# A semaphore of their own for three weight loads, and an earlier product of the weights' means

## The chip, the cores and the metric

The kernel runs on one core of a Trainium2 chip. The metric is the device time of one execution in microseconds (us). Before the change the median of three runs is 353.03 us (352.5 to 353.75).

The engines are named as the profile names them: PE is TensorE's matmul, PEld its weight load, DVE is VectorE, ACT is ScalarE, POOL is GpSimd, and SP is SyncE, which issues most of the DMAs.

## The reference

The kernel computes one block of an audio tower on x of 32 x 256 x 128, all in float32:

```
h = conv(x)        # 7 taps: for each tap k, tanh(x[last 250] @ w_k) * x shifted by k, summed over k
n = layernorm(h)   # no scale, no shift
q, k, v = n @ Wq + bq, n @ Wk + bk, n @ Wv + bv
h = h + n + softmax(mask(q k^T), over the queries) / sqrt(128) @ v
n = layernorm(h)
e = argmax(n @ Wg + bg)             # one of 8 experts for each token
h = h + n + relu(n @ W1[e] + b1[e]) @ W2[e] + b2[e]
```

## The kernel before

There are two parts. Part 1 goes over 16 groups of two batch rows: seven convolution taps (a product on PE, a tanh on ACT, a multiplication with the shifted x on DVE), the sum of the taps on POOL and DVE, the first layer norm, attention, the choice of the expert, and a scatter of the rows to a DRAM table in the order of the experts. Part 2 goes over tiles of 128 rows of that table, each with one expert's weights, and scatters the results to the output.

Every engine has an order of work written out by hand: in each, a function `step` is called for s from -2 on, and each call issues the pieces of several groups at different lags. There is no planner; the engines meet only at semaphores.

The change is in the preparation at the start, which runs inside the first steps. The query, key and value weights are not used as they are: their columns' means are taken out, the biases are folded in, and query and key weights are multiplied into one matrix `qk_s`. The pieces, in order:

- SP issues the loads at once: the taps, x of groups 0 and 1, then the query, key and gate weights (`w_in`), the value weights (`wv_s`), and the four biases (`b_in` for query and key, `bv_s`, `bg_s`). All eight of the last raise `weights_in` by 16 each (lines 392 to 396). Behind them stand x of groups 2 and 3, each waiting for the transposes of the group two before it, and then the expert weights.
- `weight_means` on PE (lines 1209 to 1215) multiplies `w_in` by a constant matrix into a PSUM bank. It stands between tap 2 and the transposes of x of group 1 (`turn_x`); behind those come taps 3 to 6 of group 0.
- `centre_weights` on DVE (lines 812 to 820) subtracts the means from `w_in` into `w_c` (line 816), then adds the scaled query and key biases into `qk_w` (line 819). It stands between the multiplications of tap 1 and tap 2 of group 0.
- `scale_values_weights` on ACT (lines 691 to 695) scales `wv_s` and `bv_s`. It stands behind the copy of x of group 1.
- `turn_weights`, `fold_weights` and what follows them make `qk_s` and the value weights, over the next two steps.

A tap has one of three PSUM banks (`conv_bank`): tap k waits until the multiplication of tap k - 3 has read its bank (lines 1144 to 1146), so tap 5 of group 0 waits for the multiplication of tap 2. POOL adds the multiplied taps: its first sum of a group (`sum_tap`, line 534) waits for the multiplication of tap 1. A product of float32 is two passes on PE, and the profile counts both.

Of the kernel before, what the change touches and what calls it, by code (L numbers as in the profile page):

```python
# [54 lines left out]
def audio_tower(nc, x, tok_w, wk, bk, wq, bq, wv, bv, w1, b1, w2, b2, wg, bg, out):  # L55
    B, TX, D = x.shape
    TAPS = tok_w.shape[2]
    L = TX - TAPS + 1
    E, _, H = w1.shape
    N = B * L  # L60
    PER = 2
# [31 lines left out]
    with ctx:  # L93
        def sb(name, shape, dt=FP32):
            return ctx.enter_context(nc.sbuf_tensor(name, shape, dt))
# [4 lines left out]
        def sem(name):  # L100
            return ctx.enter_context(nc.semaphore(name))
# [9 lines left out]
        w_in = sb("w_in", [128, 2 * D + E])  # L111
# [3 lines left out]
        wv_s = sb("wv_s", [128, D])  # L115
# [108 lines left out]
            return bank[0:HALF, 0:n * 128].rearrange("p (j c) -> p j c", c=128)  # L224

        taps_in = sem("taps_in")
        weights_in = sem("weights_in")
        values_scaled = sem("values_scaled")
        late_in = sem("late_in")
# [155 lines left out]
        @block.sync  # L385
        def _(sp):

            sp.dma_start(tokw_raw[:, :], tok_w.rearrange("d c k -> d (c k)")).then_inc(taps_in, 16)
            for g in range(2):
                sp.dma_start(x_in[:, g], x_rows[g * PER * TX:(g + 1) * PER * TX, :]  # L390
                             .rearrange("(j p) c -> p j c", p=128)).then_inc(x_loaded[g], 16)
            for dst, src in ((w_in[:, 0:D], wq), (w_in[:, D:2 * D], wk), (w_in[:, 2 * D:], wg), (wv_s[:, :], wv)):
                sp.dma_start(dst, src).then_inc(weights_in, 16)
            for dst, src in ((b_in[:, 0:D], bq), (b_in[:, D:2 * D], bk), (bv_s[:, :], bv)):
                sp.dma_start(dst, src.rearrange("(a n) -> a n", a=1).to_broadcast((128, D))).then_inc(weights_in, 16)
            sp.dma_start(bg_s[:, :], bg.rearrange("(a n) -> a n", a=1).to_broadcast((128, E))).then_inc(weights_in, 16)

            def load_x(g):
                sp.wait_ge(x_turned, g.count(1, -1))
                sp.dma_start(x_in[:, g.of(2)], x_rows[bass.ds(g.count(PER * TX), PER * TX), :]  # L400
                             .rearrange("(j p) c -> p j c", p=128)).then_inc(x_loaded[g.of(2)], 16)

            for g in range(2, 4):
                load_x(Turn(0, 2, g))

            sp.dma_start(w1_s[:, :, :], w1.rearrange("e d h -> d e h")).then_inc(late_in, 16)
            for n in range(HC):
                sp.dma_start(w2_s[:, :, n, :], w2[:, n * 128:(n + 1) * 128, :].rearrange("e p d -> p e d"))\
                  .then_inc(late_in, 16)
            sp.dma_start(b1_s[:, :, :].rearrange("p e h -> p (e h)"),  # L410
                         b1.rearrange("(a e) h -> a (e h)", a=1).to_broadcast((128, E * H))).then_inc(late_in, 16)
            sp.dma_start(b2_s[:, :, :], b2.unsqueeze(0).to_broadcast((128, E, D))).then_inc(late_in, 16)

            sp.wait_ge(padding_made, 2)
            sp.dma_start(routed[PADDING:PADDING + 128, :], padding_rows[:, :]).then_inc(padding_out, 16)

            with sp.Fori(2, GROUPS // 2) as i:
                for c in range(2):
                    load_x(Turn(i, 2, c))

            rows_at = Column(sp, 0, PADDING)

            def load_slot(j):
                if j.at_least(RING):

                    sp.wait_ge(done_out[j.of(OUTS)], (j + -RING).uses(OUTS, 16, 16))
                at = rows_at.of(j)
                sp.dma_start(tl[:, j.of(RING)], routed[bass.ds(at, 128), :]).then_inc(slot_loaded[j.of(RING)], 16)  # L430


            sp.wait_ge(table_ready, 1)
            for n in range(2):
                sp.wait_ge(routed_out[n], 16 * TILES * len(range(n, EARLY_GROUPS, 2)))
            for j in range(EARLY - 4):
                load_slot(Turn(0, RING, j))


            sp.wait_ge(ends_ready, 1)  # L440
            ends = [sp.alloc_register(f"end{e}") for e in range(E)]
            sp.load(ends, row_end[0:1, 0:E])
            for e in range(E):
                end = sp.snap(ends[e], donate=True, min_val=e * REGION, max_val=e * REGION + N)
                sp.dma_start(routed[bass.ds(end, 128), :], padding_rows[:, :]).then_inc(padding_out, 16)
            for j in range(EARLY - 4, EARLY):
                load_slot(Turn(0, RING, j))


            sp.wait_ge(table_ready, 2)  # L450
            sp.wait_ge(padding_out, 16 * (E + 1))
            for n in range(2):
                sp.wait_ge(routed_out[n], 16 * TILES * GROUPS // 2)
            for j in range(EARLY, SLOTS):
                load_slot(Turn(0, RING, j))
# [150 lines left out]
        def _(act):  # L606
            for n in range(2):
                act.wait_ge(tokw_turned, n + 1)
                src = conv_bank[n][:, :].rearrange("p (k d) -> p k d", d=D)
# [80 lines left out]

            def scale_values_weights():

                act.wait_ge(weights_in, 16 * 8)
                act.activation(wv_g[:, 0:D], wv_s[:, :], ACT.Copy, scale=READ_SCALE).then_inc(values_scaled, 1)
                act.activation(bv_g[:, 0:D], bv_s[:, :], ACT.Copy, scale=READ_SCALE).then_inc(values_scaled, 1)

# [29 lines left out]
            def step(t, s):  # L726
                if in_groups(s, -1):
                    copy_xT(t + 1)
                if s == 0:
                    scale_values_weights()  # L730
# [37 lines left out]
        def _(dve):  # L768
# [43 lines left out]
            def centre_weights():  # L812


                dve.wait_ge(fold_means, 1)
                dve.tensor_tensor(w_c[:, :], w_in[:, :], fold[0][:, 0:2 * D + E], ALU.subtract)\
                    .then_inc(fold_centred, 1)
                dve.wait_ge(fold_centred, 1)
                dve.scalar_tensor_tensor(qk_w[:, :], b_in[:, :], 1.0 / D, w_c[:, 0:2 * D], ALU.mult, ALU.add)\
                    .then_inc(fold_centred, 1)  # L820

# [207 lines left out]
            def step(t, s):  # L1029
# [8 lines left out]
                if s == 1:  # L1038
                    centre_weights()
# [70 lines left out]
        def _(pe):  # L1110
# [98 lines left out]
            def weight_means():  # L1209


                pe.wait_ge(consts_made, CONSTS)
                pe.wait_ge(weights_in, 16 * 8)
                pe.matmul(fold[0][:, 0:2 * D + E], mean_s[:, :], w_in[:, :], start=True, stop=True)\
                    .then_inc(fold_means, 1)

# [89 lines left out]
            def step(t, s):  # L1306
# [26 lines left out]
                if s == -1:  # L1333
                    weight_means()
# [44 lines left out]
```

## Time and profile before

| | before |
|---|---|
| median of the runs | 353.03 us |
| the profiled execution | 353.81 us |
| its span in the profile | 352.1 us |
| PE busy | 315.6 us (90%) |
| DVE busy | 274.3 us (78%) |
| POOL busy | 257.2 us (73%) |
| ACT busy | 242.5 us (69%) |

The span is the time from the first to the last instruction that the profile shows; the execution's own time is 1.71 us longer. Busy times are shares of the whole span, over stages that differ: PE is busy nearly without a break from about 30 to 210 us and from about 250 to 340 us. The chain of waits is followed back from the last instruction to what released it; PE holds 66% of it and a DMA 3%.

### The profile page before, as it was taken

The numbers are of one execution on the slowest core, as the hardware profiler recorded it, in microseconds if no ns is written. First come the engines' busy times: TensorE is split into PE (matmuls) and PEld (weight loads), VectorE is DVE, ScalarE is ACT, GpSimd is POOL, SyncE is SP. The second block draws the span as 40 slices with busy tenths as digits, with TensorE's granted clock in tenths as the row PEclk, the third lists the DMA queues.
The fourth block names the chain that finished last, engine by engine and source line by source line (L and its number), as shares of the span: only waits on it lengthen the run. The fifth ranks groups of instructions, "written<-read, shape, count | busy, mean of one in ns | idle before, by whom it ended". The sixth has DMA issues, their size and how long they took to land.

```text
span 352.1 us, 7013 instructions
## 1 busy us (share of the span) xinstructions
PE 315.6 (90%) x1711; PEld 225.9 (64%) x1711; DVE 274.3 (78%) x995; ACT 242.5 (69%) x713; POOL 257.2 (73%) x365
## 2 busy tenths in 40 slices
PE   7889999999999999999999988643999999999950
PEld 6446566666666666666666556432799999999940
DVE  0678899999999999999999997536477777777730
ACT  3658977877877877887887783631477777777720
POOL 4423858988988988988988987345777777777771
PEclk9999999999999999999999996896699999999995
DMA  5591011011011021011000000150135433333210
GB/s 146 182 343 32 3 30 54 8 60 55 8 60 54 10 62 52 11 59 53 9 31 23 10 31 22 38 124 16 52 98 155 110 100 95 107 88 96 64 38 0
DMA packets 28855, 22.77 MB, mean 65 GB/s; under 512 B 4243, under 2 KB 26390, under 8 KB 28688
## 3 DMA queue, kind: packets, MB, share of 16 engines
q1 hardware_dynamic: 24528, 14.03, 14.6%
q0 software_dynamic: 4288, 8.30, 7.1%
q8 instruction: 15, 0.25, 0.3%
q14 instruction: 24, 0.20, 0.2%
HBM read 13.42 MB, written 9.48 MB: 65 GB/s over the span
## 4 chain that ended last, share of the span: by engine, by line
PE 66%; POOL 13%; issue 6%; DVE 5%; ACT 4%; DMA 3%; SPq 1%; POOLq 0%; DVEq 0%; ACTq 0%
PE conv_bank L1147 17%; PE conv_bank L1270 5%; POOL routed L542 4%; PE conv_bank L1297 4%; PE read_banks L1179 4%; PE y_bank L1170 3%; PE y_bank L1189 3%; PE k_bank L1189 3%; PE read_banks L1270 2%; POOL prod L534 2%; PE read_banks L1297 2%; PE conv_bank L1289 2%; ACT m L630 2%; POOL norm L511 2%; POOL rows L511 2%
## 5 line engine op out<-in xcount | busy, mean ns | idle before, releaser
L1147 PE MATMUL conv_bank<-xT,tokw 128*128 128x500 f32 x224 | 108.1, 594 | 0.7 <-ACT xT L617 0.7
L569 POOL DMA_INDIRECT out_dram<-done_rows,tl x70 | 68.0, 972 | 23.0 <-issue 22.7
L778 DVE TENSOR_TENSOR prod<-conv_bank,xT 128x500 f32<-128x500 f32 x112 | 74.6, 668 | 7.1 <-ACT conv_bank L623 6.9
L542 POOL DMA_INDIRECT routed<-rows,row_at x64 | 63.4, 991 | 21.2 <-issue 21.2
L534 POOL TENSOR_TENSOR prod<-prod 128x500 f32<-128x500 f32 x48 | 60.1, 1252 | 10.2 <-DVE prod L778 7.5
L623 ACT ACTIVATE conv_bank<-conv_bank 128x500 f32<-128x500 f32 x112 | 62.1, 593 | 5.8 <-PE conv_bank L1147 5.6
L1147 PEld LDWEIGHTS conv_bank<-xT,tokw 128*128 128x128 f32 x224 | 37.6, 190 | 35.3 <-issue 22.0
L1020 DVE TENSOR_TENSOR res<-tl,b_s 128x128 f32<-128x128 f32 x70 | 20.5, 292 | 23.6 <-PE conv_bank L1270 9.9
L717 ACT ACTIVATE xs<-tl 128x128 f32<-128x128 f32 x70 | 33.8, 483 | 0.0
L630 ACT ACTIVATE m<-h_bank,norm 125x128 f32<-125x128 f32 x64 | 24.1, 456 | 8.9 <-POOL norm L513 8.9
L687 ACT ACTIVATE vs<-read_banks,rden 125x136 f32<-125x136 f32 x64 | 18.7, 374 | 14.5 <-DVE rden L861 14.5
L639 ACT ACTIVATE hm<-h_bank,norm,up 125x128 f32<-125x128 f32 x64 | 26.4, 480 | 0.0
L675 ACT ACTIVATE probs<-y_bank,neg_max 125x250 f32<-125x250 f32 (+1 forms) x32 | 13.1, 413 | 17.7 <-DVE neg_max L852 17.7
L783 DVE TENSOR_TENSOR prod<-prod 128x500 f32<-128x500 f32 x16 | 21.5, 1346 | 0.0
L1270 PE MATMUL conv_bank<-w_s,xsT 128*128 x54 | 19.5, 446 | 0.9 <-ACT xsT L712 0.9
L1179 PE MATMUL read_banks<-wv_x,mT 128*125 128x144 f32 x128 | 20.2, 303 | 0.0
L712 ACT ACTIVATE xsT<-conv_bank 128x128 f32<-128x128 f32 x27 | 7.5, 277 | 16.3 <-PE conv_bank L1284 16.0
L1170 PE MATMUL y_bank<-mT,qk_s 128*128 128x500 f32 x32 | 17.3, 624 | 1.1 <-ACT mT L651 1.0
L1204 PEld LDWEIGHTS read_banks<-vs,probs 125*125 125x125 f32 x64 | 10.9, 191 | 11.4 <-issue 10.5
L508 POOL TENSOR_TENSOR norm<-norm,eps_s 125x4 f32<-125x4 f32 x16 | 3.5, 220 | 19.5 <-DVE norm L809 19.4
L1189 PE MATMUL y_bank<-mT,yT 128*125 128x250 f32 (+1 forms) x64 | 16.1, 361 | 1.8 <-ACT yT L659 1.8
L1179 PEld LDWEIGHTS read_banks<-wv_x,mT 128*125 128x125 f32 x128 | 17.5, 197 | 0.0
(212 smaller groups left out, 780.6 us busy)
## 6 DMA issues: line engine op xcount, KB each, us to landing
tl<-routed SPq DMA_DIRECT2D x70, 65.5 KB, 2.0
x_in<-in_x_dram SPq DMA_DIRECT2D x16, 256.0 KB, 2.9
out_dram<-done_rows,tl POOLq DMA_INDIRECT x70, 2.3
w_s<-in_L_ffn_W_dram SPq DMA_DIRECT2D x1, 1024.0 KB, 6.0
w_s<-in_L_ffn_W_dram SPq DMA_DIRECT2D x2, 512.0 KB, 7.8
b_s<-in_L_ffn_b_dram SPq DMA_DIRECT2D x1, 1024.0 KB, 9.3
routed<-rows,row_at POOLq DMA_INDIRECT x64, 2.3
routed<-padding_rows SPq DMA_DIRECT2D x9, 65.5 KB
```

Source lines behind the costliest of these rows:

```text
L534: pool.tensor_tensor(prod[:, g.of(2), 0], prod[:, g.of(2), 0], prod[:, g.of(2), k], ALU.add)\
L542: pool.indirect_dma_start(out=routed, out_offset=bass.IndirectOffsetOnAxis(ap=row_at[:, g.of(2), j:j + 1], axis=0), in_=rows[:, g.of(2), j ...
L569: pool.indirect_dma_start(out=out_rows, out_offset=bass.IndirectOffsetOnAxis(ap=tl[:, j.of(RING), TOKEN:ROW].bitcast(UINT32), axis=0), in_ ...
L623: act.activation(bank, bank, ACT.Tanh).then_inc(conv_tanh, 1)
L630: ins = act.activation(m[0:HALF, g.of(2), j, :], tiles_of(h_bank)[:, j, :], ACT.Identity, bias=norm1[0:HALF, g.of(2), j, 0:1], scale=norm1 ...
L717: act.activation(xs[:, j.of(2)], row[:, 0:D], ACT.Identity, bias=row[:, SHIFT:SHIFT + 1], scale=row[:, RSTD:RSTD + 1]).then_inc(xs_ready, 1)
L778: dve.tensor_tensor(prod[:, g.of(2), k].rearrange("p (b t) -> p b t", b=PER), w, xT[:, g.of(2), :, k:k + L], ALU.mult).then_inc(conv_mul, 1)
L1147: pe.matmul(bank_of_tap(g, k), tokw[:, k, :], xT[:, g.of(2), :, TAPS - 1:TX], start=True, stop=True).then_inc(conv_mm, 1)
L1170: pe.matmul(y_bank[:, 0:GT], qk_s[:, :], mT[:, g.of(2)].rearrange("p j t -> p (j t)"), start=True, stop=True).then_inc(y_mm, 1)
L1179: ins = pe.matmul(values_out[:, j, 0:DV], mT[:, g.of(2), j, :], wv_x[:, :], start=True, stop=True)
L1189: pe.matmul(score_bank[b][0:HALF, lo:hi], yT[:, g.of(2), b, n * HALF:(n + 1) * HALF], mT[:, g.of(2), 2 * b + n:2 * b + 2].rearrange("p j t ...
L1270: pe.matmul(slot_bank(j)[:, D:D + H], xsT[:, j.of(2)], w1_s[:, bass.ds(e, 1), :].rearrange("p a h -> p (a h)"), start=True, stop=True)\
```

## The change

The three loads of query, key and gate weights raise a new semaphore, `products_in`. The other five loads still raise `weights_in`. The product of the means waits for the three; ACT's scaling waits for the five; and DVE gets one more wait, for the five, between the subtraction and the addition of the biases. The order of work on every engine, and of the loads, is as it was.

```
-            for dst, src in ((w_in[:, 0:D], wq), (w_in[:, D:2 * D], wk), (w_in[:, 2 * D:], wg), (wv_s[:, :], wv)):
-                sp.dma_start(dst, src).then_inc(weights_in, 16)
+            for dst, src in ((w_in[:, 0:D], wq), (w_in[:, D:2 * D], wk), (w_in[:, 2 * D:], wg)):
+                sp.dma_start(dst, src).then_inc(products_in, 16)
+            sp.dma_start(wv_s[:, :], wv).then_inc(weights_in, 16)
...
             def scale_values_weights():
-                act.wait_ge(weights_in, 16 * 8)
+                act.wait_ge(weights_in, 16 * 5)
...
                 dve.wait_ge(fold_centred, 1)
+                dve.wait_ge(weights_in, 16 * 5)
                 dve.scalar_tensor_tensor(qk_w[:, :], b_in[:, :], 1.0 / D, w_c[:, 0:2 * D], ALU.mult, ALU.add)\
...
                 pe.wait_ge(consts_made, CONSTS)
-                pe.wait_ge(weights_in, 16 * 8)
+                pe.wait_ge(products_in, 16 * 3)
                 pe.matmul(fold[0][:, 0:2 * D + E], mean_s[:, :], w_in[:, :], start=True, stop=True)\
```

## Rows read from the trace of the kernel before

**Rows 1.** The chain of waits, 0 to 30 us: start us, length us, what.
```profile
5.66 5.54 DMA bg_s<-in_L_ffn_bg_dram
...
12.46 4.22 PE conv_bank L1147 x10
```

**Rows 2.** SP's issues in order of time; then loads, with KB and us to landing.
```profile
1.26 0.97 SPq L390 DMA_DIRECT2D x_in<-in_x_dram  x2
3.29 0.43 SPq L393 DMA_DIRECT2D w_in<-in_L_ffn_Wg_dram  x1
...
x_in<-in_x_dram SPq DMA_DIRECT2D x1, 256.0 KB, 4.4
w_in<-in_L_attn_Wq_dram SPq DMA_DIRECT2D x1, 64.0 KB, 3.7
```

**Rows 3.** PE in order of time: start us, length us, line, count, idle before and releaser.
```profile
8.83 1.42 PE L1147 MATMUL conv_bank<-xT,tokw 128*128 128x500 f32 x3
...
11.34 0.68 PE L1214 MATMUL read_banks<-w_in,mean_s 128*128 128x264 f32 x2 [1.09 <-DMA bg_s<-in_L_ffn_bg_dram]
...
11.86 0.60 PE L1137 MATMUL h_bank<-ident,x_in 128*128 128x128 f32 x4
...
12.30 2.68 PE L1147 MATMUL conv_bank<-xT,tokw 128*128 128x500 f32 x6
...
13.98 2.71 PE L1147 MATMUL conv_bank<-xT,tokw 128*128 128x500 f32 x6
```

**Rows 4.** PE and its weight loads in order of time, three stretches.
```profile
11.64 0.39 PE L1214 MATMUL read_banks<-w_in,mean_s 128*128 128x264 f32 x1
...
14.74 0.30 PEld L1147 LDWEIGHTS conv_bank<-xT,tokw 128*128 128x128 f32 x2 [0.56 <-DVE prod L778]
...
22.94 0.19 PEld L1236 LDWEIGHTS read_banks<-wv_g,mean_s 128*128 128x128 f32 x1 [0.23 <-issue]
...
23.36 0.39 PE L1236 MATMUL read_banks<-wv_g,mean_s 128*128 128x136 f32 x2
```

**Rows 5.** DVE in order of time, 10 to 16 us, and one instruction of ACT.
```profile
10.05 0.68 DVE L778 TENSOR_TENSOR prod<-conv_bank,xT 128x500 f32<-128x500 f32 x1 [0.16 <-ACT conv_bank L623]
12.06 0.43 DVE L816 TENSOR_TENSOR w_c<-w_in,read_banks 128x264 f32<-128x264 f32 x1 [1.33 <-PE read_banks L1214]
12.53 0.42 DVE L819 SCALAR_TENSOR_TENSOR qk_w<-b_in,w_c 128x256 f32<-128x256 f32 x1
12.87 0.67 DVE L778 TENSOR_TENSOR prod<-conv_bank,xT 128x500 f32<-128x500 f32 x1
14.00 0.68 DVE L778 TENSOR_TENSOR prod<-conv_bank,xT 128x500 f32<-128x500 f32 x1 [0.46 <-ACT conv_bank L623]
...
12.99 0.30 ACT L694 ACTIVATE wv_g<-wv_s 128x128 f32<-128x128 f32 x1
```

**Rows 6.** POOL's sums and DVE's instructions beside them, in order of time.
```profile
10.89 1.24 POOL L534 TENSOR_TENSOR prod<-prod 128x500 f32<-128x500 f32 x1 [6.03 <-DVE prod L778]
...
25.29 1.24 POOL L534 TENSOR_TENSOR prod<-prod 128x500 f32<-128x500 f32 x1
...
40.84 1.24 POOL L534 TENSOR_TENSOR prod<-prod 128x500 f32<-128x500 f32 x1 [0.50 <-POOL prod L534]
...
17.08 0.67 DVE L783 TENSOR_TENSOR prod<-prod 128x500 f32<-128x500 f32 x1
...
25.83 0.28 DVE L829 TENSOR_TENSOR wv_c<-wv_g,read_banks 128x136 f32<-128x136 f32 x1
26.15 0.54 DVE L831 SCALAR_TENSOR_TENSOR wv_x<-bv_g,wv_c 128x136 f32<-128x136 f32 x1
...
41.31 1.30 DVE L783 TENSOR_TENSOR prod<-prod 128x500 f32<-128x500 f32 x1
```

**Rows 7.** Two stretches: length, busy us (count) by engine, PEclk, DMA share, GB/s.
```profile
200.47:203.24 2.77, 2.77 (x20) 2.58 (x21) 2.74 (x9) 1.35 (x6) 2.03 (x4) 1.00 0.05 16
213.47:218.85 5.38, 5.38 (x20) 4.84 (x21) 3.40 (x17) 1.81 (x8) 4.03 (x6) 0.50 0.07 24
```

More of the change, by code:

```diff
@@ L226, in audio_tower @@
         taps_in = sem("taps_in")
+        products_in = sem("products_in")
         weights_in = sem("weights_in")
```

## The prediction

> **What bounds the kernel now.** Four views are read, in this order. The first is the page's chain of waits, drawn out for the first 30 us. It runs through the landing of the last of eight weight and bias loads, bg_s, issued at 5.66 us and landed 5.54 us later, at 11.20 us; behind it stands an unbroken stretch of TensorE convolutions [rows 1]. So the load is on the path that sets the end, and what is saved there can reach the end. The second view is TensorE in order of time: it stands 1.09 us before the product of the weights' means (L1214, 11.34 us), which waits for all eight loads, then runs the transposes of the second group of x and goes on with the convolutions at 12.30 us [rows 3]. The third is VectorE and GpSimd in the same stretch, because VectorE's two instructions on the product (L816, L819) stand in its order ahead of the multiplication of tap 2, which frees a bank for tap 5 [rows 5, 6]. The fourth is the granted clock by stretch, which says what a matmul of the later stages costs [rows 7].
>
> **What the wait becomes.** The product reads only the query, key and gate weights. The last of them is issued at 3.29 us, and the slowest lands 3.7 us after its issue [rows 2], so all three are there by 3.29 + 3.7 = 7.0 us. The convolutions ahead of the product are three of two passes each; the last three passes start at 8.83 and every 0.42 us after, so the last at 9.67, and it has streamed by 10.09 us [rows 3]. The new wait is over 3 us earlier than that, so the plain product can follow the convolution without a gap.
>
> How early it starts is more than the 1.09 us of idle time. Before, the first weight load was also exposed: the two passes start at 11.34 and 11.64, 0.30 us apart, and the transposes follow 0.22 us after the second, at 11.86 [rows 3, 4]. Where a product of this kind follows a convolution without a wait, its weights are loaded beside the pass before: the load of L1236 starts at 22.94, 0.23 us behind the weight load ahead of it, and its first pass only at 23.36, when the convolution has streamed [rows 4]. So the product will start at 10.09 and 10.31, and the transposes at 10.53: 11.86 - 10.53 = 1.33 us earlier. The x that they turn is issued by 2.23 us and lands 4.4 us later, by 6.6 us [rows 2]. Taps 3 and 4 then start at 12.30 - 1.33 = 10.97 and 11.81; tap 4 needs the multiplication of tap 1, which ends at 10.05 + 0.68 = 10.73 [rows 5].
>
> **What VectorE does with it.** The second pass of the product takes 0.39 us, so it is complete at 10.70 and VectorE's subtraction w_c (L816) starts at about 10.74 instead of 12.06. It ends 0.43 us later, at 11.17, and the instruction behind it, qk_w (L819), would start 0.47 us behind it as before (12.06 to 12.53), at 11.21 [rows 5]. Here stands the new wait for the other five loads. They have landed at 11.20 [rows 1]; with the 0.14 us that the old wait took from landing to the matmul, the wait ends at 11.34. What is queued behind it is the multiplication of tap 2, for which tap 5 waits. By itself this wait costs VectorE 0.13 us.
>
> But qk_w reads two operands from SBUF (b_in and w_c), and GpSimd's first sum (L534, also from SBUF) runs from 10.89 to 12.13 [rows 6]. It is released by the multiplication of tap 1, which does not move. Before, qk_w ran at 12.53, after it. What such a meeting does is in the trace: a 500-column sum of two SBUF operands on VectorE takes 0.67 us alone (17.08), and 1.30 us when it starts at 41.31 inside a GpSimd sum of 40.84 to 42.08; it ends at 42.61, 0.53 us after GpSimd. The 136-column wv_x, of the same form as qk_w, starts at 25.83 + 0.32 = 26.15 inside a sum of 25.29 to 26.53, and ends at 26.69, 0.16 us after it. The subtraction ahead of it, with one operand in PSUM, has its 0.28 us beside the same sum [rows 6]; so w_c isn't held. Between 0.16 us for 136 columns and 0.53 for 500, the 256 columns of qk_w should end some 0.28 us after GpSimd (an estimate from these rows): 12.13 + 0.28 = 12.41. The new wait at 11.34 vanishes inside that hold.
>
> The Trainium skill states this as a rule that speaks against moving qk_w forward (SBUF — State Buffer, Who interferes with whom): a VectorE instruction with two SBUF inputs and a GpSimd instruction that reads SBUF exclude each other, and "Issue order, not op shape, decides who blocks". Taken literally, with all of qk_w's 0.42 us behind GpSimd's end, qk_w would end at 12.55 and the gain below would be 0.14 us smaller; the rows show that only a part of the instruction is left after the release, and I go by them.
>
> **The sum.** Before, the multiplication of tap 2 started at 12.87, 0.08 us ahead of qk_w's recorded end at 12.95 [rows 5]; now it starts at 12.33, ends 0.67 later at 13.00, and as a load released by VectorE came 0.06 us behind such an end before (14.74 behind 14.00 + 0.68), the weight load of tap 5 can start at 13.06 [rows 4, 5]. Its matmul stood 0.11 us behind that load: of the six passes of 13.98 to 16.69 the last lasts 0.58 us and starts at 16.11, so the third, three passes of 0.42 earlier, started at 14.85 [rows 3]. Tap 5 starts at 13.06 + 0.11 = 13.17. TensorE has finished tap 4 by 10.97 + 4 x 0.42 = 12.65 and stands for 0.5 us: this is what is late next. Tap 5 started at 13.98 before [rows 3], so 0.81 us are left of the 1.33. From there the stretch up to the weights' transposes is TensorE's alone: tap 6 follows 0.84 us later, at 14.01, where it stood at 14.85, and 0.81 to 0.84 us go on; I take 0.83. ScalarE's scaling of wv, which now waits for five loads, stood at 12.99 [rows 5] behind the copy of x; 1.33 us earlier is 11.66, after the landing. The x loads of group 3 and the expert weights behind them on SP's queue are released by the transposes and come 1.33 us earlier too; nothing in the first 20 us reads them. The chain goes on over TensorE without a load at its head, so 0.83 us should reach the end.
>
> Bounds: a plain shift with no collision is 1.23 us on VectorE's side and 1.33 on TensorE's. If qk_w waited out the longest GpSimd sum, or started as late as the two loads and wait allow, the gain would shrink towards zero; below nothing it can't go at this place, since qk_w starts no later than before. Elsewhere it can (third rival). The profiled execution took 353.81 us with a span of 352.1, so it would become 352.98; against the median of the runs, 353.03, which lies 0.78 us lower, the time is 353.03 - 0.83 = **352.2 us**, 0.24% less. A measurement of this kernel can tell about 0.3% from no change, 1.06 us, so this is most likely read as no change.
>
> **Rivals.** *The plain shift* (27%): qk_w slips past GpSimd's sum, and all 1.3 us arrive: 351.7 us. For it: the chain is TensorE's for 4 us after the product, and VectorE has idle time ahead of w_c. Against it: both meetings in rows 6 show the hold, and GpSimd starts 0.3 us before qk_w can.
>
> *Nothing arrives* (13%): a later wait that does not depend on the start takes the gain, or the eight loads land early in the timed runs, so that the old wait cost little: 353.0 us. For it speaks that the landing of bg_s is the only measured size here that a run can shift freely; against it, that the chain after 12.46 names TensorE and its helpers, not a load.
>
> *The clock falls elsewhere* (6%, slower). The granted clock is 0.50 from 213.47 to 218.85, where one set of scores, values and their transposes takes 5.38 us; the same instructions at clock 1.00, from 200.47 to 203.24, take 2.77 [rows 7]. The next set, at 226.46, has clock 1.00. Reaching this end of part 1 0.8 us earlier could put the fall on that set also: +2.6 us, less 0.83, is 354.8 us. It decides if the granted clock at 226 to 231 us reads 0.50 instead of 1.00. The skill has a rule for it (TensorE: Matmul & The Clock Gate, Part 1): the same kernel shows different counts of slow matmuls from run to run; the three times before, 352.5 to 353.75, leave room for 1.25 us of it, hence the small chance.
>
> That the change doesn't do what it says (the means still waiting for all eight) is excluded: the new semaphore is raised by three loads only.
>
> **How the numbers follow.** The forecast has 54%, the rivals 27, 13 and 6. Its own range is 351.8 to 352.6: 0.1 us for the estimate of the hold, and 0.3 us for the scatter of a median of runs that lie 1.25 us apart. The whole range must take in the plain shift and half of the nothing case: 351.3 to 353.3. Faster by over 0.3% needs more than 1.06 us: three quarters of the plain shift and a third of the forecast's scatter, 0.38. Within 0.3%: the rest of these and the nothing case, 0.55. Slower: the clock and scatter, 0.07.
>
> **What would show it.** The product at 10.1 with no idle time before it; w_c at 10.7; qk_w recorded over about 11.3 to 12.4, some 1.1 us long instead of 0.42, ending 0.28 us after GpSimd's first sum; TensorE idle about 0.5 us before tap 5, named as waiting for VectorE's products; the scores and the later stages 0.8 us earlier. A qk_w of 0.42 us with tap 5 at 12.65 would show the plain shift right; a product that still starts near 11.3, or a step of the later groups that stretches by what was won, would make the prediction wrong.

## The result

In 22 runs each, side by side, the changed kernel takes 352.27 us (median; 350.11 to 354.25) and the kernel before 354.40 (351.18 to 355.49): a ratio of 0.9948 by the means of the runs, with a 95% interval of 0.9929 to 0.9967. That is 1.84 us less, where 0.83 had been forecast. The 352.2 us of the forecast were met nearly to the digit, but that is luck: they were counted from a median of three runs, 353.03, and over 22 runs the kernel before takes 1.37 us more. A second comparison (12 and 35 runs, in the experiments below) gave 0.9982 (0.9951 to 1.0013), which does not exclude no change. Weighted by their intervals the two make 0.9957, give or take 0.0016, some 1.5 us. The profiled execution went from 353.81 to 353.15 us, its span from 352.1 to 351.4.

The profile after, TensorE in order of time (start us, length us, engine, line, what, count, idle before and its releaser; the lines have moved by 3, so L1217 is the product of the means that was L1214, L1140 the transposes of x, L1150 the taps):

```profile
10.07 0.61 PE L1217 MATMUL read_banks<-w_in,mean_s 128*128 128x264 f32 x2
10.51 0.60 PE L1140 MATMUL h_bank<-ident,x_in 128*128 128x128 f32 x4
10.95 1.84 PE L1150 MATMUL conv_bank<-xT,tokw 128*128 128x500 f32 x4
13.03 2.78 PE L1150 MATMUL conv_bank<-xT,tokw 128*128 128x500 f32 x6 [0.24 <-DVE prod L780]
```

The product stands at 10.07 instead of 11.34 [rows 3] without idle time before it, and the transposes come 1.35 us earlier. Then a new wait appears: before tap 5 TensorE waits for VectorE (`prod`, the multiplications). Tap 5 starts at 13.03 where it stood at 13.98; of the 1.35 us there are 0.95 left.

VectorE and GpSimd in the same stretch (L818 was L816, L822 was L819, L536 was L534):

```profile
10.03 0.68 DVE L780 TENSOR_TENSOR prod<-conv_bank,xT 128x500 f32<-128x500 f32 x1 [0.16 <-ACT conv_bank L625]
10.71 0.43 DVE L818 TENSOR_TENSOR w_c<-w_in,read_banks 128x264 f32<-128x264 f32 x1
11.71 0.67 DVE L822 SCALAR_TENSOR_TENSOR qk_w<-b_in,w_c 128x256 f32<-128x256 f32 x1 [0.57 <-DMA bg_s<-in_L_ffn_bg_dram]
12.31 1.83 DVE L780 TENSOR_TENSOR prod<-conv_bank,xT 128x500 f32<-128x500 f32 x3
...
10.87 1.24 POOL L536 TENSOR_TENSOR prod<-prod 128x500 f32<-128x500 f32 x1 [6.00 <-DVE prod L780]
```

Two things stand before the multiplication of tap 2 here. qk_w waits for the last bias until 11.71, since bg_s landed at 11.61 in this execution (11.20 in the one before, [rows 1]); and then it takes 0.67 us instead of 0.42, because GpSimd's sum runs until 12.11. It ends at 12.38, 0.27 us behind the sum. The chain of waits of the first 14 us now goes from the same load, over VectorE, to the same convolutions:

```profile
5.66 5.95 DMA bg_s<-in_L_ffn_bg_dram
...
11.71 0.67 DVE qk_w L822
12.39 0.60 DVE prod L780
12.99 0.04 issue
13.03 2.78 PE conv_bank L1150 x6
```

A mark for what the start has won is the first product with qk_s, `y_bank` of group 0 (the first y product from here on). In the kernel before, and in the changed one:

```profile
28.60 1.10 PE L1170 MATMUL y_bank<-mT,qk_s 128*128 128x500 f32 x2 [0.18 <-ACT mT L651]
```
```profile
27.74 1.10 PE L1173 MATMUL y_bank<-mT,qk_s 128*128 128x500 f32 x2 [0.19 <-ACT mT L653]
```

It comes 0.86 us earlier. At the ninth group 0.67 us of it are left (132.07 to 132.74), at the fifteenth 0.49 (210.96 to 211.45): between these two a group took 13.15 us where one took 13.12 before. Another execution of the changed kernel has 13.13, and keeps 0.70 us at the fifteenth (210.75), so the loss differs from run to run.

### The profile page after: what moved, and what is told of

It is laid out like the page before. It is cut to its first block, busy times and chain, and to the rows that moved or that the text cites. A ratio compares the mean times of both kernels' runs of the same rounds, so it can differ in the third digit from the quotient of the medians.

```text
span 351.4 us, 7014 instructions
## 1 busy us (share of the span) xinstructions
PE 315.5 (90%) x1711; PEld 226.1 (64%) x1711; DVE 274.5 (78%) x995; ACT 242.8 (69%) x713; POOL 257.7 (73%) x365
## 4 chain that ended last, share of the span: by engine, by line
PE 49%; POOL 23%; issue 9%; DVE 7%; ACT 5%; DMA 3%; SPq 1%; POOLq 0%; DVEq 0%; ACTq 0%
PE conv_bank L1150 8%; POOL routed L544 8%; POOL prod L536 5%; PE conv_bank L1273 5%; PE conv_bank L1300 4%; POOL norm L513 3%; POOL rows L513 3%; ACT m L632 3%; PE read_banks L1182 2%; PE read_banks L1273 2%; DVE prod L780 2%; PE y_bank L1173 2%; PE read_banks L1300 2%; PE conv_bank L1292 2%; PE y_bank L1192 2%
## 5 line engine op out<-in xcount | busy, mean ns | idle before, releaser
L1150 PE MATMUL conv_bank<-xT,tokw 128*128 128x500 f32 x224 | 108.3, 594 | 0.9 <-ACT xT L619 0.7
L536 POOL TENSOR_TENSOR prod<-prod 128x500 f32<-128x500 f32 x48 | 60.2, 1254 | 9.6 <-DVE prod L780 7.0
L1150 PEld LDWEIGHTS conv_bank<-xT,tokw 128*128 128x128 f32 x224 | 37.7, 190 | 35.7 <-issue 21.9
```

The costliest lines, as they stand in the source:

```text
L536: pool.tensor_tensor(prod[:, g.of(2), 0], prod[:, g.of(2), 0], prod[:, g.of(2), k], ALU.add)\
L1150: pe.matmul(bank_of_tap(g, k), tokw[:, k, :], xT[:, g.of(2), :, TAPS - 1:TX], start=True, stop=True).then_inc(conv_mm, 1)
```

## The experiments

The times of one kernel scatter by 3 to 5 us. A part of that goes with the mean granted clock of a run, the share of its full 2.4 GHz that TensorE was given: of 35 runs of the kernel before, the nine at 0.957 or more take 351.1 to 352.4 us, the others up to 356.0. Since this scatter is larger than what the start can win, the marks of the profile (the first y product above all) are given beside the ratios.

### The changed kernel again, and the wait put back

> The changed kernel again, beside the others of this call. Theory 1 (the start-up earns what its profile shows, some 0.85 us, and the rest of the measured 0.52% is scatter of the granted clock at the end of part 1): a ratio to before of 0.9976, between 0.995 and 1.000, and a time that follows the mean granted clock from run to run. Theory 2 (the biases land later in most runs than in the profiled ones, so the kernel before loses more there): 0.995 to 0.996 again, and in this profile bg_s lands after 11.6 us.

Median 352.04 us, ratio 0.9982 (0.9951 to 1.0013), as theory 1 had it, though these twelve times hardly follow the mean clock (351.5 us at 0.946, 354.4 at 0.951). The first y product stands at 27.76 us, bg_s landed at 11.17, and this time only GpSimd's sum is the limit:

```profile
10.73 0.43 DVE L818 TENSOR_TENSOR w_c<-w_in,read_banks 128x264 f32<-128x264 f32 x1
11.28 1.13 DVE L822 SCALAR_TENSOR_TENSOR qk_w<-b_in,w_c 128x256 f32<-128x256 f32 x1
```

This is what the prediction drew: qk_w recorded from 11.28 to 12.41, 1.13 us long, 0.29 us behind the end of the sum (10.88 + 1.24 = 12.12). A landing 0.44 us later, as in the first profile, changed the end of qk_w by nothing.

Putting the wait of the product back, with all else as changed:

```
                 pe.wait_ge(products_in, 16 * 3)
+                pe.wait_ge(weights_in, 16 * 5)
                 pe.matmul(fold[0][:, 0:2 * D + E], mean_s[:, :], w_in[:, :], start=True, stop=True)\
```

> The product of the means waits for the three loads and the five again; ScalarE's and VectorE's waits stay as changed. Both theories: the product starts at 11.3 to 11.8 us, right behind the landing of bg_s, qk_w lasts 0.42 us again, the scores of group 0 (the first product with qk_s) start at 28.6 to 29.0, and the time is that of before (ratio 0.998 to 1.002). If the gain came from the split itself and not from this wait, the ratio stays at 0.995.

Median 353.05 us, ratio 0.9986 (0.9955 to 1.0017): not to be told from before, but not from the changed kernel measured beside it either. The marks decide. TensorE in order of time:

```profile
6.89 2.78 PE L1150 MATMUL conv_bank<-xT,tokw 128*128 128x500 f32 x6 [0.77 <-ACT xT L619]
11.48 0.69 PE L1218 MATMUL read_banks<-w_in,mean_s 128*128 128x264 f32 x2 [1.81 <-DMA bg_s<-in_L_ffn_bg_dram]
12.00 0.60 PE L1140 MATMUL h_bank<-ident,x_in 128*128 128x128 f32 x4
12.44 4.39 PE L1150 MATMUL conv_bank<-xT,tokw 128*128 128x500 f32 x10
```

The product is back at 11.48, 0.13 us behind the landing, qk_w takes 0.42 us again, and the first y product is at 28.74. So TensorE's wait makes the gain, and the split by itself does nothing. The first line holds something that the prediction hadn't: the convolutions began at 6.89 here, 0.6 us earlier than in the kernel before, and the wait behind them grew to 1.81 us. The old wait swallowed this early start: the first y product came no earlier for it.

### What holds qk_w

Only the two biases that qk_w reads are waited for, with a semaphore of their own (ScalarE waits for the other three loads, and so does VectorE much later, in `centre_values`):

```
-            for dst, src in ((b_in[:, 0:D], bq), (b_in[:, D:2 * D], bk), (bv_s[:, :], bv)):
-                sp.dma_start(dst, src.rearrange("(a n) -> a n", a=1).to_broadcast((128, D))).then_inc(weights_in, 16)
+            for dst, src in ((b_in[:, 0:D], bq), (b_in[:, D:2 * D], bk)):
+                sp.dma_start(dst, src.rearrange("(a n) -> a n", a=1).to_broadcast((128, D))).then_inc(key_biases_in, 16)
+            sp.dma_start(bv_s[:, :], bv.rearrange("(a n) -> a n", a=1).to_broadcast((128, D))).then_inc(weights_in, 16)
...
-                dve.wait_ge(weights_in, 16 * 5)
+                dve.wait_ge(key_biases_in, 16 * 2)
```

> As changed, but qk_w waits only for the two loads of b_in that it reads, by a semaphore of their own, so the landing of bv_s and bg_s no longer stands before it. If GpSimd's first sum holds qk_w (theory of the prediction): qk_w starts near 11.2 us, is recorded some 1.2 us long, ends 0.28 us after the sum (12.4), and tap 5 still starts at 13.0 to 13.1; time as changed, within 0.1 us in the profile's first 28 us. If the late landing was the limit: qk_w ends by 11.65, tap 5 starts at 12.65, and 0.4 us are won on the changed kernel.

Median 352.11 us, ratio 0.9950 (0.9921 to 0.9978). The first y product is at 27.80, as in the changed kernel. VectorE, and GpSimd's sum:

```profile
11.23 1.22 DVE L824 SCALAR_TENSOR_TENSOR qk_w<-b_in,w_c 128x256 f32<-128x256 f32 x1
...
10.93 1.25 POOL L538 TENSOR_TENSOR prod<-prod 128x500 f32<-128x500 f32 x1 [6.07 <-DVE prod L782]
```

Freed from the landing, qk_w starts at 11.23 and still ends at 12.45, 0.27 us behind the sum at 12.18: it is the sum that holds it. Next, the sum is put behind qk_w, first with the two biases alone, then with all five loads:

```
             def sum_tap(g, k):
+                if k == 1 and g.offset == 0:
+                    pool.wait_ge(fold_centred, 2)
                 pool.wait_ge(conv_mul, g.count(TAPS, k + 1))
```

> As wait_two_biases, and GpSimd's first sum of group 0 waits until qk_w is done, so the two can't meet. If the hold is the limit: qk_w takes 0.42 us again, from 11.2 to 11.6, the multiplication of tap 2 ends by 12.2, tap 5 follows tap 4 at 12.63 without idle time on TensorE, and the scores of group 0 start 0.4 us earlier than in the changed kernel (27.35 where 27.74 stood); the time is 0.4 us under the changed one, ratio to before 0.996 by the profile alone. If the hold costs nothing: tap 5 as in the changed kernel, and the later sum costs up to 1 us.

> The changed kernel, with GpSimd's first sum of group 0 behind qk_w, and qk_w still waiting for all five loads. By theory 1 the hold is gone and the landing of bg_s (11.2 to 11.6) is the limit: qk_w runs for 0.42 us from 11.3 to 11.7 on, ends 0.25 to 0.65 us ahead of the changed kernel's 12.4, and the scores of group 0 come at 27.1 to 27.5. Rival (the split of the two biases was what won, not the later sum): 27.75.

With both edits the median is 350.24 us, ratio 0.9924 (0.9892 to 0.9957), more than the expected 0.996; seven of its twelve runs have a mean clock of 0.957 or more, against two of the twelve of the changed kernel beside it, and nothing here shows why. The first y product is at 27.11, with the convolutions begun at 7.30. VectorE and TensorE of this kernel:

```profile
11.03 0.42 DVE L826 SCALAR_TENSOR_TENSOR qk_w<-b_in,w_c 128x256 f32<-128x256 f32 x1
...
9.92 0.61 PE L1222 MATMUL read_banks<-w_in,mean_s 128*128 128x264 f32 x2
10.37 0.60 PE L1145 MATMUL h_bank<-ident,x_in 128*128 128x128 f32 x4
10.80 4.38 PE L1155 MATMUL conv_bank<-xT,tokw 128*128 128x500 f32 x10
```

qk_w takes its 0.42 us, and the ten passes of taps 3 to 6 and of the next group's first run through without a break: the whole shift, as the first rival of the prediction would have had it. With the later sum alone qk_w waits for bg_s until 11.47, takes 0.42 us, and the taps run through as well; first y product at 27.25 with the convolutions at 7.44, median 351.67, ratio 0.9936 (0.9907 to 0.9966). From the start of the convolutions the first y product lies 20.29 us off in the changed kernel (27.76 - 7.47), 19.81 in both of these (27.11 - 7.30 and 27.25 - 7.44). So the hold cost 0.48 us of the change's gain, and the later sum cost nothing here: in the changed kernel GpSimd was idle from 12.11 to 13.05.

### A later landing

Two loads of bq into a spare tile stand on SP's queue ahead of bg_s, in the kernel before and in the changed one:

```
+            for n in range(2):
+                sp.dma_start(spare[:, n], bq.rearrange("(a n) -> a n", a=1).to_broadcast((128, D))).then_inc(spare_in, 16)
             sp.dma_start(bg_s[:, :], bg.rearrange("(a n) -> a n", a=1).to_broadcast((128, E))).then_inc(weights_in, 16)
```

> The kernel before with two more broadcast loads (of bq, into a spare tile) on SP's queue ahead of bg_s, which is then issued 0.95 us later and should land near 12.3 us. Theory 1 (the old wait costs what the last landing lies behind the convolutions, one for one): the product starts 0.14 us behind the landing, near 12.4, the scores of group 0 at 29.5 to 29.8 (28.60 before), and the time is 0.9 to 1.0 us over before. Rival (the gain comes from elsewhere): no change.

> The changed kernel with the same two loads. Theory 1: the product stays at 10.1; VectorE's wait ends near 12.3 and now is the limit, since GpSimd's sum has ended at 12.1: qk_w takes 0.42 us again from about 12.35, the multiplication of tap 2 ends at 13.35, tap 5 starts near 13.5 (13.05 without the loads), and the scores of group 0 come at 28.1 to 28.3: 1.4 to 1.5 us under the kernel before with the same loads, where the plain pair stands 0.86 apart. Rival (the new wait hides any landing behind the sum): the scores at 27.75.

The sizes missed. bg_s landed at 15.43 and 16.75 us instead of 12.3, and both kernels were slower than before, by ratios of 1.0129 (1.0098 to 1.0160) and 1.0125 (1.0077 to 1.0174). The lead of 1.4 to 1.5 us that was expected of the changed kernel is not there: its first y product stands at 34.79, the other's at 34.27, with a landing 1.32 us later. The kind was as expected: in the changed kernel the product follows the convolutions at 9.44 (they had begun early, at 6.82), and VectorE's wait becomes the limit.

```profile
16.85 0.43 DVE L826 SCALAR_TENSOR_TENSOR qk_w<-b_in,w_c 128x256 f32<-128x256 f32 x1 [6.33 <-DMA bg_s<-in_L_ffn_bg_dram]
...
17.92 1.20 PE L1154 MATMUL conv_bank<-xT,tokw 128*128 128x500 f32 x1 [5.75 <-DVE prod L784]
```

A smaller dose, one load of 4 KB (bg into a spare tile) in the same place:

> The kernel before with one more load of 4 KB (the gate's bias again, into a spare tile) ahead of bg_s. The two loads of 64 KB moved the landing by 4 to 5 us and let TensorE stand for 6 us; this one should move it by 0.5 to 1 us, to 11.7 to 12.3, without a fall of the clock. Theory 1 (one for one): the product 0.14 us behind the landing, and the scores of group 0 17.4 us behind it (28.60 - 11.20 before), whether the convolutions start at 6.9 or at 7.5 us.

> The changed kernel with the same load. Theory 1: the multiplication of tap 2 follows the later of two things, GpSimd's first sum and the landing. With the convolutions at 7.5 us and the landing at 11.7 or less, the scores of group 0 stay at 27.75; with a landing at 12.0 or more, or the convolutions at 6.9 and the landing over 11.1, qk_w starts 0.1 us behind the landing and the scores come 15.9 to 16.1 us behind it. Rival (one for one as before): 16.5 us behind the landing (27.75 - 11.2) throughout.

It moved the landing too, to 12.68 and 13.08 us. The single profiled runs took 355.61 and 355.01 us, with the first y product at 31.77 and 30.65: 19.09 and 17.57 us behind the landing, where 17.4 and 15.9 to 16.1 were expected. The excess of some 1.6 us in both goes with the clock: after 2.75 and 2.31 us without work TensorE's granted clock read 0.50 for some 3 us. In the kernel before:

```profile
12.81 0.93 PE L1217 MATMUL read_banks<-w_in,mean_s 128*128 128x264 f32 x2 [2.75 <-DMA bg_s<-in_L_ffn_bg_dram]
13.53 1.06 PE L1140 MATMUL h_bank<-ident,x_in 128*128 128x128 f32 x4
14.39 5.46 PE L1150 MATMUL conv_bank<-xT,tokw 128*128 128x500 f32 x10
```
```profile
13.00:17.00 4.00, 4.00 (x10) 2.35 (x10) 1.54 (x4) 1.56 (x4) 1.24 (x1) 0.57 0.26 77
```

(The line by itself is a stretch of 4 us: busy time and count of TensorE, its weight loads, VectorE, ScalarE and GpSimd, then the granted clock, 0.57.) Against the same rows with the wait put back (0.69, 0.60 and 4.39 us for the same work) the three groups are longer by 0.24, 0.46 and 1.07 us, 1.77 in all. So the landing counts one for one in the kernel before (28.60 - 11.20 = 17.40, 28.74 - 11.35 = 17.39 with the wait put back, from convolutions at 7.47 and at 6.89, and 19.09 - 1.77 = 17.32 here). In the changed kernel it sets the time where it comes behind the sum's end (13.08 and 16.75), and did not at 11.17 and 11.61.

### The granted clock at the end of part 1

The changed kernel with 32 spare transposes in TensorE's idle stretches of the last two groups:

```
+            def keep_busy(n):
+                pe.wait_ge(conv_mul, GROUPS * TAPS - 1)
+                for _ in range(n):
+                    pe.transpose(conv_bank[2][:, 0:128], ident[:, :], ident[:, :])
...
+                if s == 16:
+                    keep_busy(18)
                 if in_groups(s, 2):
                     read(t + -2)
...
+                if s == 15:
+                    keep_busy(4)
                 if in_groups(s, 1):
                     turn_m(t + -1)
```

In the same way five stand ahead of `keys` and five ahead of the first `scores` at s = 15.

> The changed kernel with 32 spare transposes on TensorE (their results are not read) in its idle stretches of the last two groups, near 208 to 219 us. If the scatter of the times is the granted clock there: it stays 1.00 from 208 to 228 us in the profile, the last two sets of scores lie 13.1 us apart as the others do (15.2 in the changed kernel's first profile), the mean clock is 0.957 or more in nearly all runs, and the median is 350.4 to 350.9, over 1 us under the changed kernel, with a smaller scatter. If the clock there costs nothing or the scatter is of another source: median 352 to 353 and the same scatter.

Median 350.67 us, ratio 0.9909 (0.9871 to 0.9947); nine of its ten runs have a mean clock of 0.957 or more, against 2 of the 16 runs of the kernel before beside it and 5 of the 34 of the changed kernel. The extremes are as wide apart as before (348.6 to 353.25), so the smaller scatter didn't come. The granted clock of the stretch and of one us behind it (columns as above), and then of a stretch of the changed kernel in its first profile:

```profile
208.00:222.50 14.50, 11.46 (x92) 9.81 (x92) 11.89 (x62) 8.69 (x28) 10.41 (x16) 1.00 0.07 22
...
225.00:226.00 1.00, 1.00 (x4) 0.73 (x5) 0.00 (x0) 0.00 (x0) 0.93 (x1) 0.50 0.51 115
```
```profile
212.00:218.00 6.00, 5.23 (x19) 4.34 (x19) 4.39 (x22) 2.19 (x9) 4.77 (x7) 0.50 0.07 22
```

In the first the last two y products lie 12.85 us apart (210.01 to 222.86), in the second 15.17 (210.96 to 226.13). But the clock was expected to stay at 1.00 to 228 us, and it did not: behind the last y product, from about 224 to 230 us, it reads 0.50, where both the kernel before and the changed one read 1.00 at 226 to 230. The spare work did not remove the fall of the clock there; a fall came later. The second execution of the changed kernel has 13.16 (210.75 to 223.91) without any spare work:

```profile
212.60:215.37 2.77, 2.77 (x21) 2.58 (x22) 2.49 (x13) 0.00 (x0) 2.03 (x4) 1.00 0.00 0
```

So one and the same kernel runs this stretch at 1.2 GHz (0.50) or at 2.4, for 2 us of difference. With the spare work it read 1.00 there in both profiles (this one, and that of all three edits); the mean clocks of the runs and their median go with that, but where the clock falls in the timed runs is not shown. The kernel before has 15.01 there, with the wait put back 13.13. That the change itself moves the fall is not to be seen.

### All three edits

> The changed kernel with qk_w waiting for its two biases alone, GpSimd's first sum behind qk_w, and the 32 spare transposes in the last two groups. If the start and the end of part 1 are independent, the gains add: scores of group 0 at 27.2 (convolutions at 7.4 us) or 26.6 (at 6.9), the granted clock 1.00 from 208 to 222 us, a median of 349 to 350 us and a ratio to before of 0.986 to 0.990.

The two biases alone, the later sum and the spare transposes together: median 348.52 us against 352.28, ratio 0.9889 (0.9863 to 0.9915): the ratio as expected, the median a little under the 349 to 350 us. The clock reads 1.00 from 208 to 222 us and 0.50 from 224 to 230. The first y product is at 26.94 with the convolutions at 6.82, 0.3 us later than expected, since qk_w then waited 0.47 us for the second load of b_in, until 10.99. This is the fastest kernel of the study.

## Why the prediction was right, and where it was short

Point by point. *The product at 10.09, the transposes 1.33 us earlier*: 10.07, and 1.35. *w_c at 10.74, not held beside GpSimd's sum*: 10.71, 0.43 us. *qk_w held, ending 0.28 us behind the sum*: 0.27, 0.29 and 0.27 in three profiles, and so not the whole 0.42 us behind the sum. The Trainium skill (SBUF — State Buffer, Who interferes with whom) says that issue order decides who blocks. The trace agrees: the sum had begun at 10.87, before qk_w, and qk_w waited. *The new wait vanishes inside the hold*: so it did with landings at 11.17 and 11.61; with landings at 13.08 and 16.75 it is the limit. *Tap 5 at 13.17 with 0.5 us of idle time, named as waiting for VectorE*: 13.03; the profile names the wait and shows 0.24 us of it, as it counts the modelled end of the matmul before. The 0.17 us from the end of the multiplication to tap 5 (0.06 + 0.11) were too much: it ends at 12.99, and tap 5 is recorded 0.04 us behind it. *0.83 us at the later stages*: of the 0.95 us at tap 5, 0.87 are left at the weights' transposes (15.65 for 16.52), 0.86 at the first y product, 0.7 in the span.

The step that fell short is the last of the sum, where 0.83 us from one execution were carried to the median of the runs. It took the start of the convolutions, 7.47 us, for fixed. In the 13 profiles of this study it falls into two groups: seven between 7.28 and 7.51, six between 6.59 and 6.89. The kernel before follows the landing of bg_s in either case: its first y product is at 28.60, and at 28.74 with the wait put back and an early start. The changed kernel follows the convolutions, at 27.74 to 27.76 from a late start and at 27.13 from an early one (in the kernel with the spare transposes, whose start is the changed kernel's):

```profile
6.85 2.78 PE L1150 MATMUL conv_bank<-xT,tokw 128*128 128x500 f32 x6 [0.74 <-ACT xT L619]
...
27.13 1.11 PE L1173 MATMUL y_bank<-mT,qk_s 128*128 128x500 f32 x2 [0.18 <-ACT mT L653]
```

So the gain is 0.86 us with a late start. With an early one it is 28.74 - 27.13 = 1.61, or 1.22 if the kernel before had had the earlier landing of that execution (10.95 + 17.40 = 28.35). Over seven and six profiles that makes 1.0 to 1.2 us. How often the timed runs start early is not known, so that this explains the larger gain is argued and not shown. Nor do the runs decide. Of those on record with a mean clock of 0.950 to 0.953 the means are 353.83 us (17 runs before) and 352.71 (19 changed), 1.1 apart; of those measured side by side in the second comparison 353.67 (9) and 353.00 (7), 0.7 apart. The first ratio's interval is 1.2 to 2.5 us; the rest of the 1.84 is not tied to a mechanism and may be scatter, as the second comparison, at 0.18%, lies on the other side of the forecast.

The likeliest class, within 0.3%, was missed in the first comparison, whose interval begins at 0.33%; the second, -0.13 to 0.49%, can't tell. The rival in which nothing arrives is excluded by the marks, and its early landings did not come: bg_s landed between 10.95 and 11.61 us in all nine profiles without added loads. The clock rival was real as a price (2 us at 212 to 218 us), but the sign that it named did not come: the changed kernel reads 1.00 from 226 to 230 us. The rival of the plain shift needed the sum out of the way, and then came as priced (28.60 - 27.25 = 1.35 us from nearly the same start). What makes the start early or late is open. The four transposes of x ahead of it take 0.90 to 1.06 us in the seven late cases and 0.60 in the six early ones, while the column of the granted clock reads 1.00 in both. 1.06 us is also what four of them took at 13.53 in the kernel with the small load, where that column reads 0.50; so a lower clock at the start is likely, but not shown.

```profile
5.72 1.06 PE L1140 MATMUL h_bank<-ident,x_in 128*128 128x128 f32 x4
...
5.50 0.60 PE L1140 MATMUL h_bank<-ident,x_in 128*128 128x128 f32 x4
```

(The first is the changed kernel's second profile, the other that of the kernel with the spare transposes.)

## What to carry to other kernels

When a wait goes, look at what the instructions behind it will now run beside: here 0.48 of 1.33 us went to a VectorE instruction with two SBUF operands that had moved into a GpSimd sum. A wait for a late load also hides the variation of the work ahead of it: its price in one profile is a sample, and an execution in which that work comes early gains more (0.86 and at least 1.22 us here). And a semaphore should count only the loads that the waiting instruction reads, for each reader by itself.

## What the runs showed of the hardware

- One more broadcast load of 4 KB on the same queue put the landing of the load behind it at 12.68 and 13.08 us, where it stood at 11.20 and at 11.17 to 11.61: 1.5 to 1.9 us later. Two of 64 KB put it at 15.43 and 16.75: 4.2 to 5.6 us later (0.5 to 1 and about 1 us had been expected).
- TensorE's granted clock read 0.50, which is 1.2 GHz, for some 3 us behind a wait of 2.3 to 2.8 us in the start-up, which added some 1.6 us to a landing that was 1.5 to 1.9 us late.
- VectorE's instruction of 256 columns with two SBUF operands (0.42 us alone) ended 0.27 to 0.29 us behind the GpSimd sum that it had met, though it had begun 0.95 to 0.40 us ahead of the sum's end.
- With 32 spare transposes in idle stretches the granted clock read 1.00 from 208 to 222 us and 0.50 from about 224 to 230. The ratio to before, 0.9909, holds the change itself (0.9957), so the spare work is worth some 0.5%, about as much as the change; the two ratios come from separate comparisons.
